# A recurrent attention layer with experts on eight cores: banks for each parity of head, one straight order of all heads, and state products in four column tiles

## The edit

The loops over turns go; every engine has one straight list of all steps of all heads. The inversion and level banks and buffers get one copy for even and one for odd heads; the FB banks become two, and the product that needs one names the step that frees it. Load rings get three slots for experts and output weights. The state chain's products, the last transposition and the output projection are issued as four column tiles of 128x32; the largest level and the 64x64 products of its inversion as two such tiles, with zeros in the unused rows (`W6` and `B6` are cleared at the start). Routing and the shared expert become steps of the order.

```diff
-        FB = [ps("FB0"), ps("FB1"), ps("FB2")]
+        FB = [ps("FB0"), ps("FB1")]
         LV = [ps("LV0"), ps("LV1")]
-        IA, CHB, ACC = ps("IA"), ps("CHB"), ps("ACC")
+        IA = [ps("IA0"), ps("IA1")]
+        CHB, ACC = ps("CHB"), ps("ACC")
+        bank_z = bank_v = bank_vt = FB[0]
+        bank_k = bank_q = bank_e = bank_kt = FB[1]
...
+E_RING, GATE_RING, SG_RING, GU_RING, DW_RING, WO_RING = 3, 4, 6, 3, 3, 3
...
+            def columns(to, left, right, start, stop):
+
+                for b in range(NB):
+                    m = mm(to[block_of(b), :], left[:, block_of(b)], right, start=start, stop=stop)
+                return m
...
-                mm(ch_r, chunk(KpQ(u), c), S(2 * u + c % 2), start=True, stop=True).then_inc(done[f"old{c}"], 1)
+                columns(ch_r, chunk(KpQ(u), c), S(2 * u + c % 2), True, True).then_inc(sig(f"old{c}", u), 1)
...
-                mm(ch_s, chunk(ksT(u), c), U(2 * u + c % 2), start=True, stop=True).then_inc(done[f"grow{c}"], 1)
+                columns(ch_s, chunk(ksT(u), c), U(2 * u + c % 2), True, True).then_inc(sig(f"grow{c}", u), 1)
...
+                    pe.wait_ge(sig(f"keep_p{l - 1}", u), nth(f"keep_p{l - 1}", u))
+                    pe.wait_ge(sig(f"keep_b{l - 1}", u), nth(f"keep_b{l - 1}", u))
                 k, q = blocks_of(kq(u)), blocks_of(KpQ(u))
                 if l == LEV - 1:
                     for c in range(NC):
                         n = 1 if c < NC - 1 else 2
-                        at = LV6_AT + c * HALF
-                        m = mm(split(bank[0:HALF, at:at + n * HALF], HALF), chunk(kq(u), c)[:, 0:HALF],
-                               second(KpQ(u)[:, c * CH:(c + n) * CH], HALF), start=True, stop=True)
+                        at = c * HALF
+                        for b in range(NB // 2):
+                            m = mm(split(lv6(u)[block_of(b), at:at + n * HALF], HALF), k[:, c, b, :],
+                                   second(KpQ(u)[:, c * CH:(c + n) * CH], HALF), start=True, stop=True)
...
-                        m = mm(bank_w[HALF:CH, c * HALF:(c + 1) * HALF], B6[0:HALF, c, :], T64[0:HALF, c, :],
-                               start=True, stop=True)
+                        for b in range(NB // 2):
+                            m = mm(big(u)[block_of(NB // 2 + b), c * HALF:(c + 1) * HALF], B6(u)[:, c, block_of(b)],
+                                   T64(u)[:, c, :], start=True, stop=True)
```

The list of TensorE in the middle and at its end:

```diff
-            for i in range(HEADS + 6):
...
+            inv_w(7, 4); old(6, 3); inv_t(7, 4); turn_k(7, ("expert_hidden", 6)); solve(6, 3); inv_w(7, 5)
+            level(8, 0); read_out(6); inv_x(7); inv_t(7, 5); project_k(9, 0, ("copy_k", 7)); project_k(9, 1)
+            project_z(9, ("conv_v3", 8)); turn_o(6); inv_w(7, 6); norms(8); expert_down(6); inv_t(7, 6); level(8, 1)
...
+            grow(14, 2); turn_k(15, ("copy_k", 14)); inv_w(15, 6); old(14, 3); expert_gate_up(13, 0, ("copy_k", 15))
+            solve(14, 3); inv_t(15, 6); read_out(14); solve(15, 0); expert_gate_up(13, 1); grow(15, 0)
+            expert_down(12); old(15, 1); expert_gate_up(14, 0, ("expert_hidden", 13)); expert_gate_up(14, 1)
+            solve(15, 1); turn_o(14); grow(15, 1); expert_gate_up(15, 0, ("expert_hidden", 14)); old(15, 2)
+            out_project(13); solve(15, 2); expert_gate_up(15, 1); grow(15, 2); out_project(14); old(15, 3)
+            solve(15, 3); read_out(15); expert_down(13); expert_down(14); turn_o(15); expert_down(15)
+            out_project(15)
```

More of the change, by code:

```diff
@@ L127, in Tf, with Bs, B5, B6 @@
             return Tf_all[:, u % 2, :, :]
+        def Bs(u):
+            return Bs_all[:, u % 2, :, :, :]
+        def B5(u):
+            return B5_all[:, u % 2, :, :]
+        def B6(u):
+            return B6_all[:, u % 2, :, :]
+        def T64(u):
+            return T64_all[:, u % 2, :, :]
+        def Tr(u):
+            return T64(u)[:, :, 0:TILE]
+        def Ws(u):
+            return Ws_all[:, u % 2, :, :]
+        def W5(u):
+            return W5_all[:, u % 2, :, :]
+        def W6(u):
+            return W6_all[:, u % 2, :, :]
         def norm_eps(u):
@@ L186, in build @@
             series("conv_" + name, range(1, TAPS))
[L187 to L193, removed]
+        for name in ("level", "keep_b", "keep_p", "inv"):
+            series(name, range(LEV), 2)
+        for name in ("inv_w", "copy_w", "inv_t"):
+            series(name, range(1, LEV), 2)
+        for l in range(1, LEV + 1):
+            steps += [f"total{l}", f"keys{l}", f"queries{l}"]
+        steps += [f"turn_t{l}" for l in range(SMALL_LEV)]
         for name in ("solve", "copy_u"):
@@ L215, in loaded @@
             per = 32 if slots is d_gu or slots is d_wp else 16
[L216 to L226, removed]
+            eng.wait_ge(slots[u % len(slots)], per * (u // len(slots) + 1))
         def halves(ap, s):
@@ L325, in load_down @@
[L325 to L329, removed]
-            def load_out(u):
[L332 to L336, removed]
@@ L350, in _ @@
[L350 to L359, removed]
@@ L360, in _, with load_gate_up @@
-            load_out(0)
-            load_out(1)
-            for i in range(HEADS + 6):
[L363 to L368, removed]
+            def load_gate_up(e, a):
+                after(sp, "expert_up", e - GU_RING)
+                after(sp, "expert_gate", e - GU_RING)
+                cols = slice(a * 4 * P, (a + 1) * 4 * P)
+                sp.dma_start(gu[:, e % GU_RING, a, :, :, :].rearrange("p k g c -> p (k g c)"),
+                             wgu[e * P:(e + 1) * P, cols]).then_inc(d_gu[e % GU_RING], 16)
@@ new lines, in spread_routes, with load_prologue @@
+            def spread_routes(half):
+                sp.wait_ge(d_route, 16)
+                pairs = slice(half * PAIRS // 2, (half + 1) * PAIRS // 2)
+                for e in range(2):
+                    rows = route_dram.rearrange("(n e) t -> e n t", e=2)[e:e + 1, pairs, :]
+                    sp.dma_start(wbc[e * INNER:(e + 1) * INNER, pairs, :],
+                                 rows.to_broadcast([INNER, PAIRS // 2, TAIL])).then_inc(d_wbc[half], 16)
+            def load_prologue():
+                sp.dma_start(wsh_sb, wshared).then_inc(d_pw, 16)
+                sp.dma_start(wr_sb, wrouter).then_inc(d_pw, 16)
+                sp.dma_start(wsd_sb, wsh_down).then_inc(d_pw, 16)
+                sp.dma_start(mask_sb[:, :], masks).then_inc(d_mask, 16)
@@ new lines, in inv_w, with inv_t @@
+                m.then_inc(sig(f"inv_w{l}", u), 1)
+            def inv_t(u, l):
+                s = 1 << l
+                pe.wait_ge(sig(f"copy_w{l}", u), nth(f"copy_w{l}", u))
+                pe.wait_ge(sig(f"inv{l - 1}", u), nth(f"inv{l - 1}", u))
+                if l == LEV - 1:
+                    pe.wait_ge(sig("quads_hi", u), nth("quads_hi", u))
+                for c in range(NC):
+                    if l == LEV - 1:
+                        for b in range(NB // 2):
+                            m = mm(big(u)[block_of(b), c * HALF:(c + 1) * HALF], W6(u)[:, c, block_of(b)],
+                                   Tf(u)[:, c, HALF:CH], start=True, stop=True)
+                    elif l == SMALL_LEV:
+                        for b in range(0, NB, 2):
+                            snd = block_of(b + 1)
+                            m = mm(big(u)[block_of(b), c * TILE:(c + 1) * TILE], W5(u)[snd, c, :], TP(u)[snd, c, :],
@@ new lines, in turn_k @@
+            def turn_k(u, freed=None):
+                pe.wait_ge(sig(f"keys{LEV}", u), nth(f"keys{LEV}", u))
+                bank_free(freed)
+                for c in range(NC - 1):
+                    m = pe.transpose(chunk(bank_kt, c), chunk(kq(u), c), ident)
+                m.then_inc(sig("turn_k", u), 1)
+            def columns(to, left, right, start, stop):
+                for b in range(NB):
+                    m = mm(to[block_of(b), :], left[:, block_of(b)], right, start=start, stop=stop)
+                return m
@@ L560, in grow @@
+                columns(ch_u, Tf(u)[:, c, :], R(2 * u + c % 2) if c else chunk(vT(u), 0), True, True)\
+                    .then_inc(sig(f"solve{c}", u), 1)
             def grow(u, c):
-                after(pe, f"copy_u{c}", u)
+                pe.wait_ge(sig(f"copy_u{c}", u), nth(f"copy_u{c}", u))
                 if c == 0:
-                    after(pe, "copy_k", u)
-                    after(pe, f"state{NC - 2}", u - 1)
-                else:
-                    after(pe, f"state{c - 1}", u)
@@ L601, in expert_down, with beta_mm, route_turn @@
                            stop=False)
-                m.then_inc(done["expert_down"], 1)
+                m.then_inc(sig("expert_down", e), 1)
+            def beta_mm():
+                for c in range(NC):
+                    for k in range(KT):
+                        m = mm(IA[1][:, c * HEADS:(c + 1) * HEADS], xT[:, k, c * CH:(c + 1) * CH], wsh_sb[:, k, P:P + HEADS],
+                               start=k == 0, stop=k == KT - 1)
```

(95 more changed lines are left out.)

1263 lines of the change are left out of this document (695 added, 568 removed).

## What the kernel has to compute

```python
def step(S, inp):                       # for every token, per head
    qt, kt, vt, gt, bt = inp
    S = S * jnp.exp(gt)[..., :, None]
    u = (vt - jnp.einsum('bhk,bhkv->bhv', kt, S)) * bt[..., None]
    S = S + kt[..., None] * u[..., None, :]
    ot = jnp.einsum('bhk,bhkv->bhv', qt, S)
    return (S, ot)
...
q = short_conv(hidden_states @ Wq, conv_q_w)      # 4 taps, then silu; k and v the same
g = -jnp.exp(A_log) * jax.nn.softplus(g + dt_bias.reshape(1, 1, H, D))
beta = jax.nn.sigmoid(hidden_states @ Wb)
q = l2norm(q.reshape(B, T, H, D)) * D ** (-0.5)
k = l2norm(k.reshape(B, T, H, D))
o = kda_scan(q, k, v, g, beta)
o = rmsnorm(o, o_norm_w) * jax.nn.sigmoid(go)
o = o.reshape(B, T, H * D) @ Wo
...
gu = jnp.einsum('nh,eih->nei', x, gu_w)
inter_w = jax.nn.silu(gate) * up * W[:, :, None]  # W: softmax of the top 8, else 0
out = jnp.einsum('nei,ehi->nh', inter_w, dp_w)
out = out + sh_g * sh_out                         # shared expert, gated
...
x = x + s * _silu(ffn)
```

## Where the time went without the edit

| | |
|---|---|
| median time | 507.57 us (504.13 to 511.01) |
| the profiled execution | 508.19 us, span 506.2 us on its slowest core |
| TensorE (PE) busy | 437.6 us, 86% |
| its weight loads (PEld) | 331.8 us, 66% |
| VectorE (DVE) busy | 317.1 us, 63% |
| ScalarE (ACT) busy | 301.0 us, 59% |
| GpSimd (POOL) busy | 139.3 us, 28% |
| mean granted clock of the cores | 0.815 to 0.875 |
| chain that ended last | PE 68%, DVE 10%, issue 9%, ACT 7% |

### One profiled run, no edit

How to read it: one execution, slowest core, us unless ns; L and a number is a source line. 1 busy time by engine, 2 the same in 40 slices (tenths; PEclk the granted TensorE clock), 3 DMA queues, 4 the chain that set the end, 5 groups by cost and what they waited for, 6 DMA issues and landing times.

```text
span 506.2 us, 24020 instructions; the slowest of 8 cores (481.3 to 506.2 us)
## 1 busy us (share of the span) xinstructions
PE 437.6 (86%) x9875; PEld 331.8 (66%) x9875; DVE 317.1 (63%) x1097; ACT 301.0 (59%) x676; POOL 139.3 (28%) x267
## 2 busy tenths in 40 slices
PE   1986399999999979899999799898989799989873
PEld 1553267767776757677777677676767677777652
DVE  3336265868486857759495858585676759574412
ACT  3266256777576748676676757575658567672212
POOL 2022042424233322424141424233142424241100
PEclk9987577989597979788797979796979889885555
DMA  8107802031303030303012121303030110000000
GB/s 209 46 1 131 208 27 63 25 87 35 86 20 102 14 107 14 107 5 105 15 56 66 55 67 34 87 18 104 13 86 26 55 65 15 23 15 24 12 1 11
DMA packets 19612, 28.35 MB, mean 56 GB/s; under 512 B 1712, under 2 KB 9136, under 8 KB 19504
## 3 DMA queue, kind: packets, MB, share of 16 engines
q1 hardware_dynamic: 19504, 26.81, 19.7%
HBM read 26.64 MB, written 0.16 MB: 53 GB/s over the span
## 4 chain that ended last, share of the span: by engine, by line
PE 68%; DVE 10%; issue 9%; ACT 7%; SPq 3%; DMA 3%; POOL 0%; ACTq 0%; DVEq 0%
PE FB L396 7%; PE FB L388 6%; PE LV L454 5%; PE CHB L557 5%; PE IA L486 4%; PE FB L592 4%; PE IA L510 4%; PE IA L500 3%; PE FB L382 3%; DVE kq L732 3%; PE CHB L567 3%; PE ACC L600 3%; DVE act_v L723 3%; PE CHB L546 3%; PE LV L440 2%
## 5 line engine op out<-in xcount | busy, mean ns | idle before, releaser
L1339 POOL TENSOR_TENSOR kq<-kq,tot 128x256 f32<-128x256 f32 x96 | 68.4, 713 | 283.4 <-PE LV L454 172.3
L1073 ACT ACT_TABLE_LOAD x68 | 87.2, 1283 | 2.0 <-PEq L1455 0.7
L790 DVE TENSOR_TENSOR KpQ<-KpQ,tot 128x320 f32<-128x320 f32 x96 | 45.3, 472 | 50.2 <-PE LV L454 50.0
L454 PE MATMUL LV<-KpQ,kq 128*32 128x16 f32 (+1 forms) x2560 | 43.9, 201 | 22.0 <-issue 10.3
L454 PEld LDWEIGHTS LV<-KpQ,kq 128*32 128x32 f32 x2560 | 34.3, 127 | 30.3 <-issue 19.0
L388 PE MATMUL FB<-xT,wpc 128*128 128x512 f32 x64 | 46.8, 825 | 0.0
L1204 ACT ACTIVATE U<-CHB,scal 128x128 f32<-128x128 f32 x64 | 23.4, 366 | 38.0 <-PE CHB L557 38.0
L396 PE MATMUL FB<-xT,wpc 128*128 128x512 f32 x64 | 36.5, 657 | 9.3 <-DMA wpc<-wproj 4.9
L723 DVE SCALAR_TENSOR_TENSOR act_v<-FB,wpc,act_v 128x511 f32<-128x511 f32 (+2 forms) x48 | 35.8, 747 | 8.7 <-ACT act_v L1116 6.7
L592 PEld LDWEIGHTS FB<-xT,gu 128*128 128x128 f32 x256 | 33.5, 198 | 8.0 <-issue 7.9
L891 DVE SCALAR_TENSOR_TENSOR R<-vT,scal,CHB 128x128 f32<-128x128 f32 x48 | 16.7, 347 | 32.8 <-PE CHB L546 32.4
(11 more groups left out here) (175 smaller groups left out, 961.4 us busy)
## 6 DMA issues: line engine op xcount, KB each, us to landing
gu<-wgu SPq DMA_DIRECT2D x32, 256.0 KB, 3.0
wpc<-wproj SPq DMA_DIRECT2D x16, 262.0 KB, 4.2
wpc<-wproj SPq DMA_DIRECT2D x16, 256.0 KB, 3.5
dw<-wdown SPq DMA_DIRECT2D x16, 256.0 KB, 2.9
wbc<-route_rows SPq DMA_DIRECT2D x2, 1024.0 KB, 13.0
wo<-wout SPq DMA_DIRECT2D x16, 128.0 KB, 2.1
xw<-x SPq DMA_DIRECT2D x1, 512.0 KB, 3.9
pro<-wab SPq DMA_DIRECT2D x1, 256.0 KB, 5.7
```

What stands on the lines that cost most here:

```text
L454: m = mm(packed(bank[block_of(b), at:at + n * HT], n, s), k[:, c, b, :], seconds(q[:, c:c + n, b, :], s), start=True, stop=True)
L790: tt(q, q, by.to_broadcast([P, (EXT - lo) // (2 * s), s]), ALU.mult).then_inc(done[f"queries{l}"], 1)
L1073: ac.preload_act_table_set(name)
L1339: tt(k, k, by.to_broadcast([P, hi // (2 * s), s]), ALU.mult).then_inc(done[f"keys{l}"], 1)
```

## Measured

Change in run time: +3.3%.

The kernel after takes 522.84 us (median of 11 runs, 518.20 to 525.63) against 506.62 us for the kernel before beside it (10 runs, 503.11 to 514.74). The ratio is 1.033, with a 95% interval of 1.027 to 1.039: slower by 3.3%, where 8% faster was forecast. The profiled execution took 524.9 us, with a span of 522.0 us on its slowest core.

The account below looks back on a forecast made before the run. TensorE was taken to bound the steady part, with slack at the ends. 507.6 − 24 (order) − 2 (column tiles) − 6 (64x64 products, largest level) + 5 (issue) is 481; a further 16 for the clock gives 465 us, range 430 to 500.

Parts of the forecast that it names:

- the tiles cost 5 us at most: State products as column tiles in the filled stages: they gain nothing there and may lose 5 us to issue.
- tiles gain 2 us in the last state chain: Last chain: a 32-column first load instead of 128 saves some 0.2 us for each of about 12 products, 2 us.
- the order takes away 24 us of idle: Straight order over the whole kernel: 6 us from the second stage, 6 from gaps elsewhere, 12 from the drain.
- the second stage: Between 52 and 78 us: of 8.3 us of idle TensorE, the straight order takes away 6 us.
- the drain: The end, where the last head's state chain runs alone: expert products of heads 12 to 15 fill it, saving 12 us.
- fuller stages raise the clock by 16 us' worth: Stages with idle had clocks of 0.65 and 0.50, the full one 0.80; filling them gains a further 16 us.
- the largest level gains 6 us as two tiles: 64x64 products of the inversion and the largest level, as two tiles in different columns, take 6 us less.
- The strongest way to the other side: A product's four tiles run one after another, 0.88 us instead of 0.22: 615 us; slower by over 2% had 0.11.

## Afterwards

### Why the prediction was wrong

**The main cause of the measured outcome.** The state products in four column tiles each starve TensorE of instructions, in the new order and under its traffic of loads. With the products of the state chain, the last transposition and the output projection put back to one product each, and nothing else changed, the kernel takes 500.6 us instead of 522.8, and goes from 3.3% slower than before to 1.7% faster (0.983, interval 0.977 to 0.989; the same kernel with 128 tiny instructions ahead of its work, 501.1 us, had 0.994, 0.989 to 1.000). A 32-bit product is 4 instructions whole and 16 as four tiles. TensorE's code comes in blocks of 256 instructions by DMA: 80 before, 93 after, 83 with the one product. Idle time of TensorE that no semaphore explains was 20.2 us before, 44.7 after and 21.4 with the one product (means of the cores), and of the two kernels before and after every such gap of over 1 us, 65 and 136 on eight cores, ends at one place modulo 256 instructions. With all boundaries moved by half a block it was 43.1 us with four tiles and 23.9 with one product, so it isn't the luck of their places.

**That the tiles cost 5 us at most was the step that failed.** It held that tiles gain 2 us in the last state chain, and may lose 5 to issue in the filled stages. That is 3 us net; they cost 22 us. I priced a product by what it streams, and there the miss is small: at full clock four tiles take 0.35 us where one product takes 0.33, and 0.24 where it takes 0.22. The price was in what they make of the instruction stream. In the new order small products of the inversion, 32 matmuls in some 0.4 us, stand between state products. Blocks of 256 instructions that ran in under 3.5 us, their stall left out, were about 21 a core after, 9 with the one product and 8 with the tiles put into the old order; some 17, 8 and 6 of them ended in a stall of over 0.3 us. That isn't a sharp limit: after, another 17 stalls a core, with half of the idle time, ended some of the 72 slower blocks. How the fetching of code decides which block stalls wasn't measured.

**That the order takes away 24 us of idle was too much.** TensorE's waits on data fell from 40.1 to 24.6 us, by 15.5 us. But the waits for code came in their place, and TensorE's idle time in sum rose from 60.3 to 69.3 us. In the second stage, 52 to 78 us, where 6 us were to be won, TensorE's busy time fell from 17.7 to 13.6 us: an 8.0 us stall lies there, with the DMA engines 79% busy, while the routing weights are spread. That stall isn't the tiles' work: with the one product it stood at the same place with 7.5 us. From the drain I took 12 us, though its last 26 us had only 10.5 us idle. The end did get fuller: of its last 42 us TensorE was idle for 7.6, and 10.1 of the last 16 us were busy at full clock, where it was 15.5 of the last 26 at half clock.

**That fuller stages raise the clock by 16 us' worth was half right.** The clock rose, from a mean of 0.835 to 0.881, and to 0.899 with the one product. It paid nothing that can be seen, for the rest of TensorE's time (the span less its gaps of over 0.3 us) grew from 437.7 to 446.3 us, and to 448.0 with the one product. Part of that may be joints, places where the next product has another tile shape: a whole-array projection between tiled products takes 0.2 us longer at full clock, 1.05 instead of 0.86 us, 0.1 at each joint. I counted no joints at all. The changes of shape grew from 404 to 456, and to 510 with the one product; at 0.1 us each that is an estimate of 5 and 11 us. What they really cost in the new order, and what the clock gave, wasn't measured apart.

**That the largest level gains 6 us as two tiles was wrong.** Without those tiles, and with one state product, the kernel took 498.8 us against 500.6 with them, and their runs overlap: no gain shows.

So the tiles' price alone doesn't explain the distance to 465 us. With one product the kernel was still 36 us above it: against before, 16.3 us of waits on data were gone, but 10.3 us came on the rest and 1.2 on the waits for code.

**The strongest way to the other side was the wrong one.** I named tiles that run one after another, 0.88 us a product and 615 us in all. They run side by side, 0.24 to 0.35 us a product. The kernel was slower nevertheless, for a reason that I hadn't named.

**The tiles don't always cost in the same way.** Alone in the old order they make the kernel slower by 2.8% (523.0 us, interval 2.2 to 3.3%), with 5 us less of waiting for code, though its code filled 91 blocks, and 20 us more of the rest. There state products and projections stood together as whole-array products, and the tiles put joints between them: the changes of tile shape grew from 404 to 605, and 201 at 0.1 us are 20 us, an estimate. In the new order most state products stood beside tiled groups already: the changes are 510 with one product and 456 with four tiles, the rest is nearly the same (448.0 and 446.3 us), and the code was what ran short. The count isn't the whole of it: with two tiles of 64 columns there were 598 changes and 447.7 us.

**The loads are part of the cause.** With the steady traffic of weights left out, and the four tiles and every instruction kept, the kernel took 501.8 us, as little as without the tiles: the stalls fell from 44.7 to 31.3 us and the rest from 446.3 to 437.2. With one load under way at a time it took 516.1 us, with 38.8 us of stalls. The stalls of over 0.3 us were 35.9 a core after, 32.8 without the traffic and 22.0 with one product, and took 1.25, 0.95 and 0.97 us on average: the tiles make them many, and it takes tiles and traffic together to make them long. A code packet seems to wait behind loads: in the 5.3 us stall at 189 us, with the DMA engines 53% busy, it started 3 us into the stall. Whether the tiles cost anything without the traffic wasn't measured.

Open is why the cost sets in so late: the state products as two tiles of 64 columns, with a third of the added instructions, took 501.7 us, with 21.5 us of idle time that no semaphore explains, no more than one product.

### What to carry to other kernels

Count TensorE's instructions and blocks of 256, not only its streamed columns: here 17 of the 21 blocks a core that ran in under 3.5 us ended in a stall, and loads made the stalls longer. Look in the timeline for a group of equal products that is cut in two by an "issue" gap. Keep products of one tiling together, and split a product into tiles only where its neighbours are tiled alike and blocks don't already end in stalls.

### What the runs showed of the hardware that was not expected

- Of the 136 stalls for code of over 1 us after, 64 came with the DMA engines less than 10% busy: their median was 1.2 us, the longest 2.1 (3.1 with the boundaries moved). Beside other transfers they went up to 8.0 us. The three stretches before, in and after the longest stall (busy times, then clock, DMA share and GB/s); the granted clock goes from 0.67 to 0.50:

```profile
60.00:65.00 5.00, 2.35 (x144) 2.03 (x133) 3.41 (x11) 0.65 (x3) 1.94 (x3) 0.67 0.47 124
65.00:73.00 8.00, 0.15 (x10) 0.05 (x3) 0.07 (x1) 1.24 (x1) 0.60 (x1) 0.50 0.79 142
73.00:76.00 3.00, 2.84 (x37) 1.95 (x37) 2.05 (x7) 0.00 (x0) 0.00 (x0) 0.50 0.02 5
```

- After the 5.3 us stall at 189 us, which came at full clock, TensorE goes on at 0.50:

```profile
184.00:189.00 5.00, 4.71 (x169) 3.51 (x168) 3.87 (x17) 4.94 (x6) 1.71 (x2) 1.00 0.94 218
189.00:194.30 5.30, 0.03 (x4) 0.00 (x1) 0.16 (x1) 1.14 (x3) 0.00 (x0) 0.73 0.53 191
194.30:200.00 5.70, 4.68 (x135) 3.40 (x136) 2.61 (x11) 2.83 (x6) 2.89 (x6) 0.50 0.02 5
```

- A change between whole-array and tiled products cost TensorE 0.1 us at full clock, each way, and so did one from 128x32 to 32x32 tiles (0.35 instead of 0.24 us for a state product in four tiles).
